# An attention and mixture-of-experts network on one core: two 8-expert layers run in two halves of their tokens, with results gathered by position

### What does this kernel compute?

```python
x = x + 0.5 * _L0_ffn_ref(_layernorm(x), ...)    # 8 experts, top 1
x = x + _L0_attn_ref(_layernorm(x), ...)         # causal softmax attention
x = x + 0.5 * _L0_ffn_ref(_layernorm(x), ...)    # 8 experts, top 1
x = x + 0.5 * _L1_ffn_ref(_layernorm(x), ...)    # 32 routed experts, top 6
x = x + _L1_attn_ref(_layernorm(x), ...)         # linear attention with decay
x = x + 0.5 * _L1_ffn_ref(_layernorm(x), ...)

def _L0_ffn_ref(x, wr, br, w1, b1, w2, b2):
    expert_id = argmax(x @ wr + br)
    h = gelu(einsum('bsh,ehf->ebsf', x, w1) + b1)      # F = 512
    y = einsum('ebsf,efh->ebsh', h, w2) + b2
    return the row y[expert_id] of each token
```

### What does the change do?

Each 8-expert layer is cut into two halves of 16 tiles. A half has its own positions, its own sorted rows in DRAM and its own padding, with 24 sorted tiles instead of 40 for the whole. The first half's rows are scattered while the second half is normalised and routed; SyncE loads a half when its scatters have landed. The 12 groups of the two halves run as one sequence, which starts when both halves are routed; it and the chunks of the router are now written out instead of looped. SyncE stores each group's results in sorted order with one DMA, and GpSimd gathers them by position into y_tok: the first half while the groups of the second run, the second half within the first two batches of the attention, or within units 1 to 16 of the pipeline. Token ids no longer travel with the rows. Both buffers of sorted rows are zeroed at the start. Attention batches 2 to 5 are written out.

```diff
+HALF_T = TILES // 2
+HALF_C = CHUNKS // 2
+SLOT_T = -(-(HALF_T + E0 - 1) // (2 * CHUNK_T)) * 2 * CHUNK_T
 GROUPS_T = SLOT_T // CHUNK_T
-ROW = 2 * P + 2
+ROW = 2 * P
...
                 if n == "before":
                     sp_zero(sp, 0)
+                if n == "block_ones":
+                    sp_zero(sp, 1)
...
+        def first_dve(v, s, n, half):
             loaded(v, "br")
-
-            def norm(c, p):
-                normalise(v, xn[:, p], c * CHUNK_T, CHUNK_T).then_inc(S("p1_xn"), 1)
-
-            def body(c, p, ahead, last):
-                n = c + q * CHUNKS
-                v.wait_ge(S("p1_xh"), n + 1)
-                v.tensor_tensor(XL[:, cols(c)], PS[:, p, :], XH[:, cols(c)], ALU.subtract).then_inc(S("p1_xl"), 1)
-                tiles = bass.ds(c * CHUNK_T, CHUNK_T)
-                if ahead and not quarter:
-                    follow(c, p)
-                v.wait_ge(S("p1_logits"), n + 1)
-                ps = PS[:, 2 + p, 0:CHUNK_T * rn].rearrange("p (k e) -> p k e", e=rn)
-                v.scalar_tensor_tensor(sc0[:, tiles, :], ps, INV_A,
-                                       plain["br"][:, :].unsqueeze(1).broadcast_to([P, CHUNK_T, rn]), ALU.mult,
+            cs = half_chunks(half)
+
+            def norm(c):
+                ln_ready(v, s, c // (CHUNKS // PARTS))
+                if c > 1:
+
+                    v.wait_ge(S("p1_rl"), n * CHUNKS + c - 1)
+                normalise(v, xn[:, c % 2], c * CHUNK_T, CHUNK_T).then_inc(S("p1_xn"), 1)
+
+            norm(cs[0])
+            norm(cs[1])
...
+                if c + 2 in cs:
+                    norm(c + 2)
...
+        def f0_scatter(g, n, k):
+            half = k // HALF_T
+            g.indirect_dma_start(out=t[f"sorted_x{half}"], out_offset=bass.IndirectOffsetOnAxis(ap=pos[:, k:k + 1], axis=0),
+                                 in_=rows[:, k, :], in_offset=None).then_inc(S(f"f0_scatter{half}"), 16)
+
+        def f0_gather(g, n, k):
+            half = k // HALF_T
+            if k % HALF_T == 0:
+                for p in range(2):
+                    g.wait_ge(S(f"f0_stored{p}"), 16 * (GROUPS_T // 2) * (2 * n + half + 1))
+            g.indirect_dma_start(out=y_tok[:, k, :], out_offset=None, in_=t[f"sorted_y{2 * n + half}"],
+                                 in_offset=bass.IndirectOffsetOnAxis(ap=pos[:, k:k + 1], axis=0))\
+             .then_inc(S(f"f0_back{k // PART_T}"), 16)
+
+        def f0_add(g, n, quarter, piece):
+            a = slice(quarter * PART_T + 2 * piece, quarter * PART_T + 2 * piece + 2)
+            if piece == 0:
+                g.wait_ge(S(f"f0_back{quarter}"), 16 * PART_T * (n + 1))
+            ins = g.tensor_tensor(X[:, a, :], X[:, a, :], y_tok[:, a, :], ALU.add)
+            if piece == PART_T // 2 - 1:
+                ins.then_inc(S("f0_added"), 1)
 
         def f0_pool(g, s, n):
-
-            def low_rows(c, p, ahead, last):
-                g.wait_ge(S("p1_rh"), c + n * CHUNKS + 1)
-                tiles = bass.ds(c * CHUNK_T, CHUNK_T)
-                g.tensor_tensor(rows[:, tiles, P:2 * P], xn[:, p, :, :], rows[:, tiles, 0:P], ALU.subtract).then_inc(S("p1_rl"), 1)
-
-            chunks(g, low_rows)
-            g.iota(row_ids.rearrange("p t d -> p (t d)"), pattern=[[P, TILES]], base=1, channel_multiplier=1).then_inc(S("f0_ids"), 1)
-
-
-            g.wait_ge(S("f0_ids"), n + 1)
-            g.wait_ge(S("sorted_zero"), 16 * GROUPS_T * (n + 1))
-            g.wait_ge(S("f0_pos"), n + 1)
-            for k in range(TILES):
-                g.indirect_dma_start(out=t[f"sorted_x{n}"], out_offset=bass.IndirectOffsetOnAxis(ap=pos[:, k:k + 1], axis=0),
-                                     in_=rows[:, k, :], in_offset=None).then_inc(S("f0_scatter"), 16)
-
-
-            if n == 0:
-                g.iota(spare[:, :], pattern=[[P, SLOT_T]], base=TOKENS + 1, channel_multiplier=1).then_inc(S("f0_spare"), 1)
-            for i in range(GROUPS_T // 2):
-                g.wait_ge(S(f"f0_xs{i}"), 16 * (n + 1))
-            slots = slot_ids.rearrange("p j d -> p (j d)")
-            g.tensor_scalar(empty[:, :], slots, 0.0, None, ALU.is_equal).then_inc(S("f0_empty"), 1)
-            g.wait_ge(S("f0_spare"), 1)
-            g.wait_ge(S("f0_empty"), n + 1)
-            g.tensor_tensor(target[:, :], empty[:, :], spare[:, :], ALU.mult).then_inc(S("f0_spared"), 1)
-            g.wait_ge(S("f0_spared"), n + 1)
-            g.tensor_tensor(target[:, :], target[:, :], slots, ALU.add).then_inc(S("f0_target"), 1)
-            g.wait_ge(S("f0_target"), n + 1)
-
-            for j in range(SLOT_T):
-                group, k = j // CHUNK_T, j % CHUNK_T
-                if k == 0:
-
-                    g.wait_ge(S("f0_y"), n * GROUPS_T + group + 1)
-                g.indirect_dma_start(out=t["tokens_y"], out_offset=bass.IndirectOffsetOnAxis(ap=target[:, j:j + 1], axis=0),
-                                     in_=y_out[:, group % 2, k, :], in_offset=None).then_inc(S(f"f0_stored{group % 2}"), 16)
-
-            for k in range(PARTS):
-                a = slice(k * PART_T, (k + 1) * PART_T)
-                g.wait_ge(S(f"f0_back{k}"), 16 * (n + 1))
-                g.tensor_tensor(X[:, a, :], X[:, a, :], y_tok[:, a, :], ALU.add).then_inc(S("f0_added"), 1)
-                if k and s + 1 < len(stages):
-                    ln_pool(g, s + 1, k - 1)
-                if k == 0 and s + 1 == len(stages):
-                    pre_rstd_pool(g, 0)
+            def low_rows(c):
+                g.wait_ge(S("p1_rh"), n * CHUNKS + c + 1)
+                tiles = slice(c * CHUNK_T, (c + 1) * CHUNK_T)
+                g.tensor_tensor(rows[:, tiles, P:2 * P], xn[:, c % 2, :, :], rows[:, tiles, 0:P], ALU.subtract).then_inc(S("p1_rl"), 1)
+
+            for c in half_chunks(0):
+                low_rows(c)
+            g.wait_ge(S("p1_rl"), n * CHUNKS + HALF_C)
+            g.wait_ge(S("f0_pos"), 2 * n + 1)
+            g.wait_ge(S("sorted_zero0"), 16 * GROUPS_T)
+            for k in range(HALF_T):
+                f0_scatter(g, n, k)
+                if n == 0 and k in (1, 2):
+                    ln_pool(g, 0, k + 1)
+                if k % CHUNK_T == CHUNK_T - 1:
+                    low_rows(HALF_C + k // CHUNK_T)
+            g.wait_ge(S("p1_rl"), (n + 1) * CHUNKS)
+            g.wait_ge(S("f0_pos"), 2 * n + 2)
+            g.wait_ge(S("sorted_zero1"), 16 * GROUPS_T)
+            for k in range(HALF_T, TILES):
+                f0_scatter(g, n, k)
+
+            for half in range(2):
+                g.wait_ge(S(f"f0_scatter{half}"), 16 * HALF_T * (n + 1))
+            for k in range(HALF_T):
+                f0_gather(g, n, k)
+            for quarter in range(2):
+                for piece in range(PART_T // 2):
+                    f0_add(g, n, quarter, piece)
             if s + 1 < len(stages):
-                ln_pool(g, s + 1, PARTS - 1)
+                ln_pool(g, s + 1, 0)
+                ln_pool(g, s + 1, 1)
...
-            sp.wait_ge(S("f0_expert"), n + 1)
-            split_ready(sp, "w1", "w2", "b1")
-            sp.wait_ge(S("f0_scatter"), 16 * TILES * (n + 1))
-            for g in range(GROUPS_T // 2):
-                a = slice(g * 2 * CHUNK_T, (g + 1) * 2 * CHUNK_T)
-                sp.dma_start(xs[:, a, :], sx_v[n][:, a, :]).then_inc(S(f"f0_xs{g}"), 16)
-            if n == 0:
-                sp_zero(sp, 1)
-
-            for p in range(2):
-                sp.wait_ge(S(f"f0_stored{p}"), 16 * SLOT_T // 2 * (n + 1))
-            for k in range(PARTS):
-                a = slice(k * PART_T, (k + 1) * PART_T)
-                sp.dma_start(y_tok[:, a, :], ty_v[:, a, :]).then_inc(S(f"f0_back{k}"), 16)
-
-
-        def groups(eng, n, body):
-
-
-
-            pairs, once = GROUPS_T // 2, 16 * CHUNK_T
-            for p in range(2):
-                body(p, p, p == 0, True, False, once * n * pairs or None)
-            with eng.Fori(1, pairs - 1) as j:
-                for p in range(2):
-                    body(j * 2 + p, p, False, True, False, (j + n * pairs) * once)
-            for p in range(2):
-                body(GROUPS_T - 2 + p, p, False, False, p == 1, once * (n * pairs + pairs - 1))
-
-        def f0_pe(pe, n):
+            for half in range(2):
+                sp.wait_ge(S(f"f0_scatter{half}"), 16 * HALF_T * (n + 1))
+                for i in range(GROUPS_T // 2):
+                    a = slice(i * 2 * CHUNK_T, (i + 1) * 2 * CHUNK_T)
+                    sp.dma_start(xs[:, half, a, :], sx_v[half][:, a, :]).then_inc(S(f"f0_xs{half * (GROUPS_T // 2) + i}"), 16)
+            for g in range(2 * GROUPS_T):
+                half, i = divmod(g, GROUPS_T)
+                sp.wait_ge(S("f0_y"), 2 * n * GROUPS_T + g + 1)
+                sp.dma_start(sy_v[2 * n + half][:, i * CHUNK_T:(i + 1) * CHUNK_T, :], y_out[:, g % 2, :, :])\
+                  .then_inc(S(f"f0_stored{g % 2}"), 16)
+
+
+
+        def f0_pe(pe, n, regs):
             split_ready(pe, "w1", "w2", "b1", "b2")
```

(288 more changed lines are left out.)

111 lines of the change are left out of this document (29 added, 82 removed).

### Where does the old version spend its time?

The page is one execution under the profiler, slowest core; times in us unless marked ns, Lnnn a source line. Parts: engine busy times, 40 slices in busy tenths (PEclk is TensorE's granted clock), DMA queues, the critical chain, the costliest instruction groups (busy, mean ns, idle before and its releaser), DMA issues.

```text
span 1445.7 us, 27623 instructions
## 1 busy us (share of the span) xinstructions
PE 1128.8 (78%) x9028; PEld 660.4 (46%) x9029; DVE 978.6 (68%) x2377; ACT 722.9 (50%) x1197; POOL 693.4 (48%) x822
## 2 busy tenths in 40 slices
PE   3108992799999997504996499999999999999998
PEld 2007661466666554403664244544544544445443
DVE  6614443888888884632442588888888788888875
ACT  2303332255555554311331467676776776666665
POOL 5562334333333334363334466655565565565664
PEclk9999995799999997556998699999999999999999
DMA  9237002000000000023001443333354333334453
GB/s 217 100 110 122 23 22 73 1 2 0 0 0 0 0 1 1 0 97 94 24 22 58 90 119 110 113 101 102 110 117 105 112 105 110 111 107 116 118 142 103
DMA packets 89016, 106.93 MB, mean 74 GB/s; under 512 B 13902, under 2 KB 52560, under 8 KB 88284
## 3 DMA queue, kind: packets, MB, share of 16 engines
q1 hardware_dynamic: 84316, 96.29, 25.6%
q0 software_dynamic: 4608, 9.48, 2.0%
HBM read 87.82 MB, written 17.90 MB: 73 GB/s over the span
## 4 chain that ended last, share of the span: by engine, by line
PE 35%; issue 25%; POOL 15%; DVE 15%; ACT 6%; DMA 2%; POOLq 0%; SPq 0%; DVEq 0%; ACTq 0%
POOL R L1688 5%; POOL sorted_x L529 5%; PE PS L1116 4%; PE PS L1118 4%; PE PS L1117 4%; PE PS L636 2%; DVE PS L1242 2%; DVE R L1254 2%; PE PS L1139 2%; PE PS L624 2%; PE PS L620 2%; PE PS L1141 2%; PE PS L1140 2%; POOL carrier L1685 2%; PE PS L626 1%
## 5 line engine op out<-in xcount | busy, mean ns | idle before, releaser
L1195 POOL TENSOR_TENSOR R<-R 128x512 f16<-128x512 f32 x256 | 297.5, 1163 | 245.0 <-ACT R L1181 244.4
L1242 DVE SCALAR_TENSOR_TENSOR PS<-PS,R 128x512 f32<-128x512 f32 x256 | 177.1, 692 | 104.4 <-ACT R L1175 53.3
L1181 ACT ACTIVATE R<-R 128x512 f16<-128x512 f32 x256 | 160.6, 627 | 140.2 <-DVE R L1254 139.9
L1254 DVE TENSOR_TENSOR R<-PS,R 128x512 f32<-128x512 f32 x256 | 174.8, 683 | 3.7 <-DMA R<-routed 0.2
L1175 ACT ACTIVATE R<-PS 128x512 f32<-128x512 f32 x256 | 150.7, 589 | 41.7 <-PE PS L1118 40.2
L551 POOL DMA_INDIRECT tokens_y<-R,target x80 | 81.4, 1017 | 140.5 <-ACT R L706 121.5
L1506 ACT ACTIVATE R<-PS 128x768 f32<-128x768 f32 x128 | 103.5, 809 | 52.3 <-PE PS L1389 50.4
L1685 POOL TENSOR_TENSOR carrier<-minus_half 128x1 f32<-128x1 f32 x128 | 25.6, 200 | 210.6 <-ACT R L1506 210.6
L1139 PE MATMUL PS<-R,wd_hi 128*128 128x512 f16 x256 | 97.7, 382 | 26.1 <-POOL R L1195 25.1
L699 ACT ACTIVATE R<-PS 128x512 f32<-128x512 f32 x80 | 47.8, 597 | 126.0 <-PE PS L626 86.3
L609 PE MATMUL PS<-ident,R 128*128 128x128 f16 x80 | 16.7, 248 | 120.2 <-DMA R<-sorted_x 117.2
(11 more groups left out here) (293 smaller groups left out, 3095.7 us busy)
## 6 DMA issues: line engine op xcount, KB each, us to landing
R<-routed SPq DMA_DIRECT2D x512, 128.0 KB, 3.1
sorted_x<-zeros SPq DMA_DIRECT2D x20, 258.0 KB, 10.3
R<-sorted_x SPq DMA_DIRECT2D x10, 516.0 KB, 6.8
R<-in_w SPq DMA_DIRECT2D x2, 2048.0 KB, 9.3
R<-tokens_y SPq DMA_DIRECT2D x8, 512.0 KB, 6.2
X<-in_x SPq DMA_DIRECT2D x4, 512.0 KB, 5.0
out<-X SPq DMA_DIRECT2D x8, 256.0 KB, 3.2
tokens_y<-R,target POOLq DMA_INDIRECT x80, 2.2
```

The costliest lines, as they stand in the source:

```text
L1181: act.activation(h_hi[:, (u - 1) % H_BUF, :], t2[:, (u - 1) % 2, :], ACT.Copy).then_inc(S("f1_hi"), 1)
L1195: g.tensor_tensor(h_lo[:, u % H_BUF, :], t2[:, u % 2, :], h_hi[:, u % H_BUF, :], ALU.subtract).then_inc(S("f1_lo"), 1)
L1242: v.scalar_tensor_tensor(PS[:, 2 + b, :], PS[:, 2 + b, :], INV_A, gate[:, u % G_BUF, :], ALU.mult, ALU.mult)\
L1254: v.tensor_tensor(t2[:, b, :], PS[:, 2 + b, :], w_rows[:, u % W_BUF, :], ALU.mult).then_inc(S("f1_t2"), 1)
```

### How long did it take before?

| what | value |
|---|---|
| median of 3 runs | 1446.35 us (1446.13 to 1448.21) |
| profiled execution's own time | 1447.43 us |
| its span in the trace | 1445.7 us, mean granted clock 0.925 |
| PE busy | 1128.8 us (78%) |
| DVE busy | 978.6 us (68%) |
| ACT busy | 722.9 us (50%) |
| POOL busy | 693.4 us (48%) |
| chain that ended last | PE 35%, issue 25%, POOL 15%, DVE 15%, ACT 6% |

### What happened to the run time?

The kernel now needs 1.7% less time.

The changed kernel takes 1422.08 us, the median of 4 runs (1420.59 to 1424.08), against 1446.96 us for the kernel before (1446.13 to 1448.21, 4 runs). The ratio is 0.983, with a 95% interval of 0.9813 to 0.9846: about 25 us less, faster by 1.7%.

The account below looks back on a forecast made before the run. Around each 8-expert layer the core waits for GpSimd and DMA; inside, groups keep TensorE busy. First layer +11 us, second -14, sum about -3: 1443 us, between 1422 and 1468.

Parts of the forecast that it names:

- the groups were to cost 24 us more in each layer: Groups of each 8-expert layer: 12 instead of 10, about 10.5 us each written out, growing from about 104 to about 128 us.
- The strongest way to the other side: Groups in both layers: written-out ones still take the looped 11.5 us, adding about 11 us per layer, 1465 us; no own chance.
- The front of the second layer: Before the second layer's groups: second routing some 10 us later, splits behind it, groups start at about 651: -19 us.
- The front of the first layer: Before the first layer's groups: second half's routing ends at about 76, groups start near 105 as before: 0 us.
- Behind the groups: After each layer's groups: first layer -10 us, with decay-table set-up exposed; second -19 us, the first half's X being ready.
- The attention and the pipeline: Later stages: shorter cold clock stretch and unlooped attention batches -4 us, statistics leaving attention's start about 3 us more, pipeline gathers +4 us.
- The gathers in the pipeline: Pipeline behind the second layer: gathers beside GpSimd's own work there cost +4 us.

### Why was the prediction only partly right?

**The main cause of the measured outcome.** The changed kernel took 1422.08 us against 1446.96. The 25 us come from time in which TensorE waited for GpSimd's scatters and for transfers around the two 8-expert layers. By the traces, the stretches in front of the groups got 9.4 and 18.0 us shorter and those behind them 10.6 and 19.8 us, 57.8 us in all. The groups, 12 instead of 10 in each layer, took 11.2 and 11.6 us back, the later pipeline 6.1 and the attention 2.6. The 26.3 us that remain are the difference of the two spans. The groups' share hides a second gain, which has nothing to do with the halves: four more groups at 10.1 us are 40 us, and they cost only 22.8, since a written-out group is over 1 us shorter than a looped one. As an estimate from these figures, with the groups left in their loop the change would have gained some 9 us. No run took one of these parts away by itself, so the division is read from two traces.

The measured time lay inside the stated range of 1422 to 1468 us by 0.08 us, with two of four runs below it. That it lay inside is luck: the sum gave a gain of 3 us, and 25 were measured.

**The step that failed: the groups were to cost 24 us more in each layer.** They cost 11.2 and 11.6 us. This term alone, 25 us too large over both layers, is more than the whole 22 us by which the gain exceeded the forecast one. The prediction counted 104 us for the ten groups, up to an eviction that the chain of waits shows at 777.88 us; that one belongs to the ninth group. Behind it the chain follows GpSimd's queue, and the tenth eviction, at 782.75 us, is not on it. From the first product to the last eviction the ten groups really took 109 us (673.90 to 782.75). And the twelve took 120 us, not the 128 of the forecast, since a written-out group took 10.1 us and not about 10.5. The first nine evictions of a layer in the kernel before lie 11.2 us apart on average, (215.42 - 126.1) / 8; in the changed one they lie 10.1 apart. So two more groups add about 20 us and a faster period takes 9 back.

**The strongest way to the other side did not come.** It was that written-out groups would still take the 11.5 us of looped ones, for 1465 us. None did. The kernel before already held the evidence: a group outside its loop took 10.20 us with the same scatters beside it.

**The front of the second layer was nearly right.** The forecast was that the second routing comes some 10 us later, that the splitting of weights queued behind it ends last, and that the groups start near 651 us of the old time line, 19 us earlier. They start 66.5 us after the layer's first normalisation instead of 84.5: -18.0 us. The last split ends at 646.3 us, and the first group's copy follows at once. The second routing came 12 us later rather than 10, counted from the first normalisation (45.5 us against 33.7), as 12.3 us of its path lie in GpSimd's queue, behind scatters of the first half.

**The front of the first layer was wrong: 0 us forecast, -9.4 measured.** The prediction had the first routing wait for constants queued behind twelve zeroing transfers, and so the second routing end at about 76 us. It ended at 65.5. Ten transfers had kept the queue for 15.71 us before and took 10.8 us each to land; at that pace the wait would have ended near 41 us. With rows of 512 instead of 516 bytes they landed in 4.6 us at about 345 GB/s, and it ended at 29.6. By this count, an estimate, the whole 9.4 us hangs on the faster zeroing, which came with the token ids leaving the rows and not with the halves. The chain of splits behind the second routing was as forecast, 25.9 us (65.45 to 91.35 us); the load of sorted rows behind it put the groups 7.0 us later, where the forecast had left about 3.

**Behind the groups it was right in size.** For the first layer -10 us was forecast and 10.6 measured; three loads of ScalarE's function tables and the small operations between them, once hidden behind the scatters, and a quarter's statistics after them fill the gap that is left. For the second, -19 was forecast and -19.8 measured, but that match is partly luck. The forecast measured from the ninth group's eviction, 4.9 us too early. Two things that it left out made up for this: the next stage's statistics moved ahead of the last eviction, and from the operation behind them to the first unit it took 17.7 us where it had taken 20.1.

**The attention and the pipeline were set too low.** Shorter stretches at the low clock, written-out attention batches and statistics moved away from the attention's start were to give 7 us; the attention took 2.6 us more instead. It now has 16 gathers between the masks of its first two batches, and the statistics of two quarters in the fourth and fifth. The traces tell them apart, by the time from the first exponential of one batch to that of the next. The first three batches, with the gathers and the adds, took 21.0, 18.3 and 18.8 us against 20.1, 18.9 and 18.8 before. The fourth and fifth took 24.3 and 21.3 us against 18.8 and 18.9, with VectorE busy 19.6 and 17.9 us where it had been busy 15.6. So the statistics that left the attention's start, where 4.2 us were gained, cost 7.9 us where they went, and the prediction had put that cost at nothing. The granted clock in these two batches was 0.79 and 0.92 where it had been 1.00; how much of the 7.9 us is the clock's stays open. Writing out batches gained nothing that shows: the third and the sixth took 18.8 us, as in the loop. The fourth batch, before and after (its length, busy time and instructions of PE, PEld, DVE, ACT and POOL, granted clock, DMA share and GB/s):

```profile
333.40:352.20 18.80, 17.11 (x218) 11.36 (x216) 15.61 (x37) 10.58 (x19) 6.28 (x16) 1.00 0.00 0
320.70:345.00 24.30, 21.83 (x223) 14.79 (x218) 19.60 (x53) 10.90 (x19) 7.86 (x17) 0.79 0.01 2
```

The gathers in the pipeline were to cost 4 us, and the pipeline takes 6.1 us more. GpSimd's timeline of the changed kernel, behind the second layer:

```profile
798.34 0.96 POOL L488 DMA_INDIRECT R<-sorted_y,pos  x1
799.32 1.16 POOL L1144 TENSOR_TENSOR R<-R 128x512 f16<-128x512 f32 x1
800.64 0.96 POOL L488 DMA_INDIRECT R<-sorted_y,pos  x1 [0.16 <-issue]
801.63 1.16 POOL L1144 TENSOR_TENSOR R<-R 128x512 f16<-128x512 f32 x1
```

A unit's own work and a gather take 2.3 us of GpSimd's time here, hardly less than the 2.4 us in which a unit passes ((1445.7 - 820.0) / 256). With the chunks' scaling and a square root on top GpSimd falls behind, and the chain of waits from 808 to 830 us runs through its gathers. TensorE was busy 32.1 of the 37 us from 803 to 840, 34.8 in the stretch of the kernel before that lies as far from its first unit. Counted from the first unit of each kernel, the changed one is level with the other at the seventh, 5.0 us behind at the nineteenth and 5.2 at the last, so these 5.2 us belong to the units with the gathers.

### What carries over to other kernels?

When a scatter stands between two stages, look for what ends last once it is halved: here it was a chain of weight splits in another queue, which itself started late behind the halved scatters. Work that moves out of a gap has a price where it goes: statistics that gave 4.2 us at the attention's start took 7.9 us in its middle. Before you size a stretch by the chain of waits, look up the last instruction of that stretch on its own engine, since the chain passes by work that ends behind a busier queue. And where a kernel has both looped and written-out copies of the same body, their two lengths in the trace are a free measurement of the loop.

### What the traces showed of the hardware

Zeroing with rows of 516 bytes was slow: mostly 130 to 190 GB/s and 10.8 us for a transfer of 258 KB, against about 345 GB/s and 4.6 us for one of 256 KB with rows of 512 bytes, in the same place of the two kernels. No run changed the row's length alone. The Trainium skill, "DMA: Bandwidth & Descriptors", section Specifications, asks for at least 512 bytes per transfer for full rate. The traces agree that 512 suffices for 345 GB/s, but the 516-byte rows are above that bound too and were slow, so here the measurement decides.

Scatters that began while VectorE worked on a wide operation with two inputs took longer; those that had begun just before it did not. GpSimd's timeline of the changed kernel, beside VectorE's split of w1 (65.36 us, 4.43 us long):

```profile
65.33 0.98 POOL L480 DMA_INDIRECT sorted_x<-R,pos  x1 [2.16 <-issue]
66.62 4.00 POOL L480 DMA_INDIRECT sorted_x<-R,pos  x1 [0.30 <-issue]
70.93 1.81 POOL L480 DMA_INDIRECT sorted_x<-R,pos  x1 [0.30 <-issue]
73.04 0.96 POOL L480 DMA_INDIRECT sorted_x<-R,pos  x1 [0.30 <-issue]
```

One took 4.00 us instead of 0.96 and ended 0.8 us behind the split; so did those beside a second split of that size (4.06 us) and two of half of it (2.83 us each). The kernel before has a scatter of 3.88 us beside the same split. The Trainium skill, "GPSIMD Engine Reference", section Specifications, says that GpSimd shares its SBUF interfaces with VectorE and contends with its operations on two inputs; the trace agrees, with a scatter stretched by 3 us.
